# The offset convolution reads the queries from PSUM, and ScalarE's copies of the queries move behind the GELU and the offsets' tanh

## The chip, the cores and the metric

One Trainium2 chip, 8 cores. Each core works alone on 2 of the 16 images; all run the same program on the same weights. The metric is the time of one launch on the device in microseconds (us), that of the slowest core. Engines are named as the profile names them: PE (TensorE, matmuls), DVE (VectorE), ACT (ScalarE), POOL (GpSimd) and SP (SyncE, which issues the DMAs here).

## What is computed

One block of a vision model on 16 images of 256 channels and 16x16 pixels. A deformable attention comes first; a soft mixture of experts follows.

```python
xn = layernorm_c(_ln_c(x)) * ln_g + ln_b             # 4 windows of 8x8 an image
q = einsum('bgihw,goi->bgohw', xn, wq)               # queries
o = gelu(conv(q, off_w1, stride 4, 6x6 taps, one filter a channel) + off_b1)
offsets = tanh(einsum('bchw,oc->bohw', o, off_w2)) * 4
vgrid = grid + offsets                               # 2x2 keys a window and group
kv = grid_sample_bilinear(xn, vgrid);  k = wk kv;  v = wv kv
pos = query_grid - vgrid                             # for the position bias
bias = relu(relu(sign(pos) * log1p(|pos|) @ w1 + b1) @ w2 + b2) @ w3 + b3
x = x + out_w (softmax(q k + bias) v) + out_b
t = _ln_t(tokens(x));  logits = rms(t) . rms(slot_embeds)
slots = softmax(logits, tokens) t;  processed = gelu(slots @ w1) @ w2   # 8 experts x 128 slots
x = t + softmax(logits, slots) processed
```

## The kernel before, in words

Each engine has its own hand-written list of steps (small functions called in a fixed order), and semaphores tie the lists together: a step waits for a count and its last instruction raises one. Nothing is reordered, so what stands behind a waiting instruction on its engine waits too.

The work around the change is the start of the program. SP issues eight loads at once (L304 to L311): the two images `xs`, four parts of the small operands, the slot embeddings and `w1`. DVE normalises the pixels (L476 to L489) into `xn_tok`. PE transposes them (`normed_channels`, L1272), ACT applies gain and bias (`normed`, L952, out `xn_ch`), and PE makes the queries of each image with four matmul records (`queries`, L1281) in `ps_q[0]` and `ps_q[1]`, banks 2 and 3. ACT copies them to `q` in SBUF (`queries` of ACT, L940). DVE's `offset_conv(m)` makes, for each of 4 keys, the product of a 5x5 patch of `q` and the taps (`L522`, four instructions of 100 elements an image, out `h`, which is `h1` used as scratch), and sums 25 products each (`L528`, out `conv_sum`).

From there the chain is short and narrow. ACT: GELU (L962, `off_act`). PE: the offsets by group (L1289, in bank 0). ACT: tanh (L966, `th_g`). DVE: `key_positions` (L543, L549, L554, L556), then `offsets` (L536, `off_exp`). ACT loads the table of Ln (L945), takes the logarithm (L983), and loads the table of tanh (L945). DVE's `positions` (L583, L588, L592) writes `pos_in`. PE makes the sampling offsets from `off_exp` (L1297) and, once `pos_in` is there, the first layer of the position bias (`layer1`, L1349 and L1350); ACT's first relu (L997, out `h`) follows. Between `offset_conv` and `key_positions` DVE has one large step, `norm_gain` (L504, 1024 elements).

PE's list has filler matmuls on zeros in it, `keep_clock(n)` (L1266): six behind the queries, four behind L1289, four behind L1297, two behind the first `layer1` steps. POOL, meanwhile, prepares the weights of the bias net (`bias_weights`, `bias_weights_by_block`, L363 to L374, 512 elements each, and `bias_row`, L383 to L396, on 32 partitions), and then waits for `pos_in` to spread it (`spread_positions`, L347).

Later the program is one long run of PE work: the bias layers, the attention, and from about a third of the span on the mixture of experts in products of high and low parts (L1255). `h1` buffers, `h2` buffers and a ring of four PSUM banks couple the engines.

Of the kernel before, what the change touches and what calls it, by code (L numbers as in the profile page):

```python
# [26 lines left out]
IMAGES = BATCH // CORES  # L27
# [3 lines left out]
TOK = 256  # L31
# [5 lines left out]
PATCHES = 4  # L37
KEYS = 4
WIN = 8
# [88 lines left out]
def alike(n):  # L128

    return sum((i in BIAS_ON_DVE) == (n in BIAS_ON_DVE) for i in range(n + 1))  # L130
# [18 lines left out]
def program(nc, x, small, w1, w2, slot_embeds, out):  # L149

    TERMS = ((0, 0), (1, 0), (0, 1))
    with ExitStack() as scope:
        def sem(name):
            return scope.enter_context(nc.semaphore(name))
# [10 lines left out]
        def col(name):  # L165
            first, end = COLS[name]
            return cols[:, first:end]
# [40 lines left out]
        with ExitStack() as early_scope:  # L208
            def at(name, shape, dt=F32):
                return sb(name, shape, dt, early_scope)  # L210
# [5 lines left out]
            q = at("q", [P, TT * P])  # L216
# [32 lines left out]
        ps_normed, ps_q, ps_grp = banks[0:2], banks[2:4], banks[0][:, 0:PJ]  # L249
# [19 lines left out]
        g = type("Signals", (), {n: sem(n) for n in names.split()})  # L269
# [30 lines left out]
        with nc.Block() as block:  # L300
# [164 lines left out]
            def _(dve):  # L465
# [46 lines left out]

                def offset_conv(m):

                    dve.wait_ge(g.q_ready, m + 1)
                    part = slice(PATCHES * m, PATCHES * m + PATCHES)
                    qv = q[:].rearrange("p (n y x) -> p n y x", n=IMAGES * PATCHES, y=WIN)[:, part]
                    taps = col("off_w1").rearrange("p (y x) -> p y x", y=OFF_K)
                    for key in range(KEYS):
                        r, s = key // 2, key % 2  # L520
                        tap = taps[:, 1 - r:1 - r + TAP, 1 - s:1 - s + TAP]
                        dve.tensor_tensor(prod[:, part, key].rearrange("p n (y x) -> p n y x", y=TAP),  # L522
                                          qv[:, :, 3 * r:3 * r + TAP, 3 * s:3 * s + TAP],
                                          tap.unsqueeze(1).broadcast_to([P, PATCHES, TAP, TAP]), ALU.mult)\
                            .then_inc(g.prod_ready, 1)
                    dve.wait_ge(g.prod_ready, KEYS * (m + 1))
                    keys = slice(PATCHES * KEYS * m, PATCHES * KEYS * (m + 1))
                    dve.tensor_reduce(conv_sum[:, keys], prod[:, part].rearrange("p n k t -> p (n k) t"), axis=AX_X,  # L528
                                      op=ALU.add).then_inc(g.conv_ready, 1)
# [272 lines left out]

                norm()
                offset_conv(0)
                offset_conv(1)
                norm_gain()
                key_positions()
# [130 lines left out]
            def _(act):  # L938
                def copy(dst, src, **kw):
                    return act.activation(dst, src, ACT.Copy, **kw)  # L940

                def load_table(function, i):

                    act.wait_ge(g.warm_ready, 1)
                    act.activation(warm[:, i + 1:i + 2], warm[:, 0:1], function)  # L945

                def normed(m):
                    act.wait_ge(g.xnT_ready, m + 1)
                    act.wait_ge(g.early, 16)
                    for h in range(HALVES):  # L950
                        part = slice(h * TOK, (h + 1) * TOK)
                        act.activation(xn_ch[:, m, part], ps_normed[m][:, part], ACT.Identity,  # L952
                                       bias=col("ln_b_ch")[:, h:h + 1], scale=col("ln_g_ch")[:, h:h + 1])\
                            .then_inc(g.xn_ch_ready, 1)

                def queries(m):
                    act.wait_ge(g.q_ps_ready, m + 1)
                    copy(q[:, m * TOK:(m + 1) * TOK], ps_q[m][:, 0:TOK]).then_inc(g.q_ready, 1)

                def offset_gelu():  # L960
                    act.wait_ge(g.conv_ready, IMAGES)
                    act.activation(off_act[:], conv_sum[:], ACT.Gelu, bias=col("off_b1")).then_inc(g.off_act_ready, 1)  # L962

                def offset_tanh_by_group():
                    act.wait_ge(g.grp_ready, 1)
                    act.activation(th_g[:].rearrange("p (t k w) -> p t k w", t=TT, w=2),  # L966
                                   ps_grp.rearrange("p (t w k) -> p t k w", t=TT, w=2), ACT.Tanh)\
                        .then_inc(g.th_g_ready, 1)
# [148 lines left out]
                load_table(ACT.Gelu, 0)  # L1117
                normed(0)
                normed(1)
                queries(0)  # L1120
                queries(1)
                offset_gelu()
                offset_tanh_by_group()
                load_table(ACT.Ln, 1)
                position_log()
                load_table(ACT.Tanh, 2)
# [115 lines left out]
            def _(pe):  # L1242
                ALL = slice(None)

                def tile(i, width=P):
                    return slice(i * width, (i + 1) * width)
# [109 lines left out]
                def layer2(n):  # L1356
                    pe.wait_ge(g.h1_ready, n + 1)
                    ps = ps_h2[n % 2]
                    if n == 0:

                        pe.wait_ge(g.q_ready, IMAGES)
                        pe.wait_ge(g.th_g_ready, 1)
                        pe.wait_ge(g.b2_rows_done, 1)
                        pe.wait_ge(g.b2_sum_done, 1)
                    elif n >= 2:
                        pe.wait_ge(g.h2_dve_ready if n - 2 in BIAS_ON_DVE else g.h2_act_ready, alike(n - 2))

                    pe.matmul(ps.rearrange("p (j m) -> p j m", m=P), b2_sum[:],  # L1368
                              b2_rows[:].unsqueeze(1).broadcast_to([BLOCK, KEYS, P]), start=True, stop=False)
                    for j in range(KEYS):  # L1370
                        last = pe.matmul(ps[:, tile(j)], h1[:, n % 2, tile(j)], col("cpb_w2"), start=False, stop=j == KEYS - 1)  # L1371
                    last.then_inc(g.h2_ps_ready, 1)
# [152 lines left out]
                layer1(1)  # L1525
                keep_clock(2)
                layer2(0)
                layer1(2)
                layer2(1)
                layer1(3)  # L1530
                samples()
                layer2(2)
                layer1(4)
                layer2(3)
# [204 lines left out]
```

## Time and profile before

| | us |
|---|---|
| median of 3 runs | 211.77 (211.09 to 212.22) |
| the profiled execution, its own time | 211.3 |
| its span, slowest core (core 2) | 209.5 |
| spans of the 8 cores | 206.9 to 209.5 |
| PE busy on core 2 | 194.2 (93%) |
| DVE, ACT, POOL busy | 118.0, 95.1, 80.6 |

The span runs from a core's first to its last instruction. The time of an execution is 1.8 us over the longest span. Rows of the timeline below give start, duration, engine, line of the kernel, operation, output and inputs with their shapes, and how often it comes in the row; in brackets stands the idle time of the engine just before it and what ended that. A PE record's end is modelled and neighbours overlap. PEclk is the TensorE clock that was granted, 1.00 for 2.4 GHz and 0.50 for 1.2 GHz.

### The profile page before, as it was taken

To read this page: it belongs to the slowest core of one execution; us is meant where nothing else is said; L and a number is where in the kernel's file an instruction comes from. 1 tells how busy PE (TensorE), PEld (TensorE's weight loads), DVE (VectorE), ACT (ScalarE), POOL (GpSimd) and SP (SyncE) were. 2 spreads that over 40 slices of the span, in tenths; PEclk is the share of its full clock that TensorE was granted. 3 is DMA by queue.
4 is the path that set the end of the run, shared out by engine and by line. 5 is a ranking of instruction groups with operands and counts; after the bars stand their busy time and mean duration, and the time that the engine had idled before them with its cause. 6 is when DMAs were issued, how large, how long until landed. Compare 5 with 4: busy or idle time off the path is not lost.

```text
span 209.5 us, 3124 instructions; the slowest of 8 cores (206.9 to 209.5 us)
## 1 busy us (share of the span) xinstructions
PE 194.2 (93%) x1165; PEld 162.9 (78%) x1165; DVE 118.0 (56%) x233; ACT 95.1 (45%) x189; POOL 80.6 (38%) x79
## 2 busy tenths in 40 slices
PE   7256999999999999989999999999999999999994
PEld 5133678677677886879889887889899888999994
DVE  2449862889989799657714627909661212222251
ACT  2041777655465379752332517597630331312240
POOL 2196229947246100442742404004170333444400
PEclk9958599999999999999999999999999999999999
DMA  5997000051000000000000000000001000000001
GB/s 120 274 270 218 20 0 3 0 150 55 0 0 0 0 3 0 0 2 3 2 0 3 2 0 0 3 0 0 0 3 50 0 3 0 0 0 3 0 0 50
DMA packets 4062, 6.48 MB, mean 31 GB/s; under 512 B 208, under 2 KB 3408, under 8 KB 4048
## 3 DMA queue, kind: packets, MB, share of 16 engines
q1 hardware_dynamic: 4048, 6.29, 10.8%
q8 instruction: 9, 0.15, 0.3%
q14 instruction: 5, 0.04, 0.1%
HBM read 5.76 MB, written 0.52 MB: 30 GB/s over the span
## 4 chain that ended last, share of the span: by engine, by line
PE 77%; DVE 9%; DMA 3%; ACT 3%; POOL 3%; issue 2%; SPq 0%; ACTq 0%; DVEq 0%; POOLq 0%
PE bank L1255 58%; PE bank L1371 4%; DMA xs<-x 3%; PE bank L1455 2%; PE bank L1446 2%; PE bank L1368 2%; PE bank L1266 2%; DVE h L522 1%; DVE xn_tok L489 1%; PE bank L1436 1%; DVE xn_f L698 1%; POOL disp_hi L347 1%; PE bank L1297 1%; PE bank L1354 1%; DVE bias L630 1%
## 5 line engine op out<-in xcount | busy, mean ns | idle before, releaser
L357 POOL TENSOR_TENSOR hidden_lo<-h_f,hidden_hi 128x512 fp32r<-128x512 f32 x32 | 41.5, 1298 | 80.8 <-DVE hidden_hi L777 80.8
L777 DVE CAST hidden_hi<-h_f 128x512 fp32r<-128x512 f32 x32 | 21.5, 674 | 48.4 <-ACT h_f L1086 48.2
L1086 ACT ACTIVATE h_f<-bank,col_rec 128x512 f32<-128x512 f32 x32 | 21.8, 689 | 53.0 <-PE bank L1255 51.4
L1255 PE MATMUL bank<-comb_hi,hidden_hi 128*128 128x256 f32 x128 | 36.9, 288 | 0.7 <-issue 0.7
L1255 PE MATMUL bank<-comb_lo,hidden_hi 128*128 128x256 f32 x128 | 36.2, 283 | 0.0
L1255 PE MATMUL bank<-comb_hi,hidden_lo 128*128 128x256 f32 x128 | 36.2, 283 | 0.0
L1255 PE MATMUL bank<-z_hi,disp_hi 128*128 128x512 f32 x64 | 25.8, 403 | 0.3 <-issue 0.3
L1255 PEld LDWEIGHTS bank<-comb_hi,hidden_hi 128*128 128x128 f32 x128 | 24.4, 191 | 1.1 <-POOL hidden_lo L357 0.9
L1255 PE MATMUL bank<-z_hi,disp_lo 128*128 128x512 f32 x64 | 25.2, 393 | 0.0
L1255 PE MATMUL bank<-z_lo,disp_hi 128*128 128x512 f32 x64 | 25.2, 393 | 0.0
L1255 PEld LDWEIGHTS bank<-comb_hi,hidden_lo 128*128 128x128 f32 x128 | 24.5, 191 | 0.2
L1255 PEld LDWEIGHTS bank<-comb_lo,hidden_hi 128*128 128x128 f32 x128 | 24.5, 191 | 0.0
L1371 PE MATMUL bank<-small_operands,h 128*128 128x128 f32 x128 | 18.5, 288 | 0.0
L1371 PEld LDWEIGHTS bank<-small_operands,h 128*128 128x128 f32 x128 | 15.5, 191 | 3.9 <-issue 3.9
L339 POOL TENSOR_TENSOR h<-h,small_operands 128x512 f32<-128x512 f32 x11 | 12.0, 1101 | 10.3 <-ACT h L1003 10.3
L1266 PE MATMUL bank<-blank 128*128 128x512 f32 x33 | 13.2, 552 | 1.5 <-POOL blank L427 1.5
L1255 PEld LDWEIGHTS bank<-z_hi,disp_hi 128*128 128x128 f32 x64 | 12.0, 188 | 3.1 <-issue 0.7
L1255 PEld LDWEIGHTS bank<-z_lo,disp_hi 128*128 128x128 f32 x64 | 12.0, 187 | 2.8
L1255 PEld LDWEIGHTS bank<-z_hi,disp_lo 128*128 128x128 f32 x64 | 12.1, 188 | 2.1
L630 DVE TENSOR_REDUCE bias<-h 128x8 f32<-128x512 f32 x16 | 10.3, 675 | 4.7 <-POOL h L339 4.7
L997 ACT ACTIVATE h<-bank,small_operands 128x512 f32<-128x512 f32 x16 | 11.0, 684 | 3.1 <-PE bank L1350 1.9
L1266 PEld LDWEIGHTS bank<-blank 128*128 128x128 f32 x33 | 8.6, 273 | 4.1 <-POOL blank L427 1.5
(175 smaller groups left out, 374.6 us busy)
## 6 DMA issues: line engine op xcount, KB each, us to landing
w_in<-w SPq DMA_DIRECT2D x2, 1024.0 KB, 11.8
logits<-slot_embeds SPq DMA_DIRECT2D x1, 1024.0 KB, 17.0
small_operands<-small SPq DMA_DIRECT2D x1, 842.5 KB, 11.1
small_operands<-small SPq DMA_DIRECT2D x1, 602.5 KB, 9.0
xs<-x SPq DMA_DIRECT2D x2, 256.0 KB, 4.9
out<-xs SPq DMA_DIRECT2D x4, 128.0 KB, 1.7
small_operands<-small SPq DMA_DIRECT2D x1, 385.0 KB, 17.5
small_operands<-small SPq DMA_DIRECT2D x1, 212.5 KB, 4.5
```

What stands on the lines that cost most here:

```text
L339: pool.tensor_tensor(buf, buf, col("cpb_w3").unsqueeze(1).broadcast_to([P, KEYS, P]), ALU.mult)\
L357: pool.tensor_tensor(lo, h_f[:, i % 2], hi.bitcast(F32), ALU.subtract).then_inc(g.h_lo_ready, 1)
L630: dve.tensor_reduce(bias[:, TILES * m + t, :, 2 * pair:2 * pair + 2], h2[:, n % H2_BUFS].rearrange("p (j i m) -> p j i m", j=KEYS, i=2), a ...
L777: dve.tensor_copy(h_p[s % 2][0][:, fh * BANK:(fh + 1) * BANK], h_f[:, i % 2]).then_inc(g.h_hi_ready, 1)
L997: act.activation(h1[:, n % 2], ps_pre[n % 2], ACT.Relu, bias=col("cpb_b1")).then_inc(g.h1_ready, 1)
L1086: act.activation(h_f[:, i % 2], ring_bank("up", p, i)[:], ACT.Gelu, scale=col_rec[:, p, i // 2:i // 2 + 1])\
L1255: last = pe.matmul(ps, stationary[u], moving[v], start=first and i == 0 and j == 0, stop=final and i == len(steps) - 1 and j == len(TERMS) ...
L1266: pe.matmul((ring[RING_BANKS - 1] if bank is None else bank)[:], blank[:, 0:P], blank[:], start=True, stop=True)
L1368: pe.matmul(ps.rearrange("p (j m) -> p j m", m=P), b2_sum[:], b2_rows[:].unsqueeze(1).broadcast_to([BLOCK, KEYS, P]), start=True, stop=False)
L1371: last = pe.matmul(ps[:, tile(j)], h1[:, n % 2, tile(j)], col("cpb_w2"), start=False, stop=j == KEYS - 1)
L1446: last = pe.transpose(ps[:, tile(e)], dispT[:, 4 * half + e, tile(t)], ident)
L1455: last = pe.transpose(ps[:, e * TOK + t * P:e * TOK + (t + 1) * P], logits[:, t, tile(2 * k + e)], ident)
```

## The change

`offset_conv` reads `ps_q[m]` in PSUM and waits for PE's queries (`q_ps_ready`) instead of ACT's copy (`q_ready`). In ACT's list, the copies go behind the GELU and behind the tanh by group. `layer2(0)`, whose bank is that of the queries, waits for the convolution as well.

```diff
                 def offset_conv(m):
 
-                    dve.wait_ge(g.q_ready, m + 1)
+                    dve.wait_ge(g.q_ps_ready, m + 1)
                     part = slice(PATCHES * m, PATCHES * m + PATCHES)
-                    qv = q[:].rearrange("p (n y x) -> p n y x", n=IMAGES * PATCHES, y=WIN)[:, part]
+                    qv = ps_q[m][:, 0:TOK].rearrange("p (n y x) -> p n y x", n=PATCHES, y=WIN)
...
                 normed(1)
+                offset_gelu()
                 queries(0)
+                offset_tanh_by_group()
                 queries(1)
-                offset_gelu()
-                offset_tanh_by_group()
                 load_table(ACT.Ln, 1)
...
                         pe.wait_ge(g.q_ready, IMAGES)
+                        pe.wait_ge(g.conv_ready, IMAGES)
                         pe.wait_ge(g.th_g_ready, 1)
```

DVE's list at the convolution, old rows with - and new ones with +; `bank` is a PSUM bank, here that of the queries:

```order
 L489 TENSOR_SCALAR xn_tok<-xs,mv,rstd 128x256 [waits rstd_ready]
-L522 TENSOR_TENSOR h<-q,small_operands 128x4x25 [waits q_ready]
-L522 TENSOR_TENSOR h<-q,small_operands 128x4x25 x3
+L522 TENSOR_TENSOR h<-bank,small_operands 128x4x25 [waits q_ps_ready]
+L522 TENSOR_TENSOR h<-bank,small_operands 128x4x25 x3
 L528 TENSOR_REDUCE conv_sum<-h 128x16 [waits prod_ready]
```

The eight multiplies keep their place; their first input and what the first of each four waits for are others.

ACT's list from the normed channels to the table of Ln:

```order
 L952 ACTIVATE xn_ch<-bank,small_operands 128x256 [waits early,xnT_ready]
 L952 ACTIVATE xn_ch<-bank,small_operands 128x256
-L940 ACTIVATE q<-bank 128x256 [waits q_ps_ready] x2
 L962 ACTIVATE off_act<-conv_sum,small_operands 128x32 [waits conv_ready]
+L940 ACTIVATE q<-bank 128x256 [waits q_ps_ready]
 L966 ACTIVATE th_g<-bank 128x32 [waits grp_ready]
+L940 ACTIVATE q<-bank 128x256 [waits q_ps_ready]
 L945 ACT_TABLE_LOAD
 L945 ACTIVATE warm<-warm 128x1 [waits warm_ready]
```

One copy now stands between GELU and tanh, the other between tanh and the table load.

## Rows read from the trace of the kernel before

**Rows 1.** Spans and mean granted clock of each core.

```profile
core 2: 209.5 us, clock 0.967
core 3: 208.5 us, clock 0.967
...
core 6: 207.1 us, clock 0.975
```

**Rows 2.** Timeline of ACT: first relu, core 2, then core 6.

```profile
27.29 0.69 ACT L997 ACTIVATE h<-bank,small_operands 128x512 f32<-128x512 f32 x1 [1.86 <-PE bank L1350]
...
24.80 0.69 ACT L997 ACTIVATE h<-bank,small_operands 128x512 f32<-128x512 f32 x1 [0.89 <-PE bank L1350]
```

**Rows 3.** Chain that ended last, core 2: start us, us, what.

```profile
15.22 0.39 ACT q L940
15.64 2.04 DVE h L522 x4
```

**Rows 4.** Timeline of DVE, core 2: multiplies and sum of the second image.

```profile
18.20 0.86 DVE L522 TENSOR_TENSOR h<-q,small_operands 128x100 f32<-128x100 f32 x4
19.09 0.57 DVE L528 TENSOR_REDUCE conv_sum<-h 128x16 f32<-128x400 f32 x1
```

**Rows 5.** Timeline of POOL and DVE around the first multiply, core 2.

```profile
15.43 1.09 POOL L374 TENSOR_TENSOR cpb_w<-cpb_w,small_operands 128x512 fp32r<-128x512 f32 x1
...
15.64 1.00 DVE L522 TENSOR_TENSOR h<-q,small_operands 128x100 f32<-128x100 f32 x1 [2.26 <-ACT q L940]
```

**Rows 6.** Groups by line of DVE from 14 to 38 us, core 2: count | busy us, mean ns | idle before.

```profile
L601 DVE TENSOR_TENSOR kv_m<-bank,small_operands 128x256 f32<-128x256 f32 x2 | 0.7, 415 | 0.0
...
L549 DVE TENSOR_TENSOR xn_ch<-vg_m,small_operands 128x256 f32<-128x256 f32 x1 | 0.4, 426 | 0.0
```

**Rows 7.** Timeline of POOL and DVE from 36 to 38 us, core 2.

```profile
35.91 2.37 POOL L421 TENSOR_TENSOR w_lo<-w_in,w_hi 128x1024 fp32r<-128x1024 f32 x1
...
36.58 0.75 DVE L601 TENSOR_TENSOR kv_m<-bank,small_operands 128x256 f32<-128x256 f32 x2
```

**Rows 8.** Timeline of DVE around the offsets, core 2.

```profile
19.58 1.22 DVE L504 TENSOR_TENSOR xn_tok<-xn_tok,small_operands 128x1024 f32<-128x1024 f32 x1
20.96 0.19 DVE L543 SCALAR_TENSOR_TENSOR vg_m<-th_g,small_operands 128x32 f32<-128x32 f32 x1 [0.16 <-ACT th_g L966]
...
23.89 0.89 DVE L592 SCALAR_TENSOR_TENSOR pos_in<-xn_ch,small_operands,pos_in 64x256 fp32r<-64x256 f32 x2
```

**Rows 9.** Timeline of ACT: table of Ln and logarithm, core 2.

```profile
20.94 1.28 ACT L945 ACT_TABLE_LOAD   x1
...
22.34 0.40 ACT L983 ACTIVATE xn_ch<-xn_ch 128x256 f32<-128x256 f32 x1
```

**Rows 10.** Timeline of PE from the offsets to the first layer, core 2.

```profile
20.16 0.53 PE L1289 MATMUL bank<-off_act,small_operands 128*128 128x32 f32 x2 [2.00 <-ACT off_act L962]
...
22.66 2.07 PE L1297 MATMUL bank<-off_exp,small_operands 128*128 128x256 f32 x4
...
26.24 0.63 PE L1349 MATMUL bank<-pos_in,cpb_w 128*128 128x512 f32 x1
```

**Rows 11.** Windows, PE: stretch, us, busy, PEclk, DMA, GB/s; core 2, then 6.

```profile
20.30:27.00 6.70, 6.59 (x16) 0.50 0.07 26
...
19.30:22.60 3.30, 2.16 (x10) 1.00 0.27 111
```

**Rows 12.** Timeline of PE and ACT, core 6.

```profile
15.60 2.93 PE L1266 MATMUL bank<-blank 128*128 128x512 f32 x6
19.47 0.38 PE L1289 MATMUL bank<-off_act,small_operands 128*128 128x32 f32 x2 [0.94 <-ACT off_act L962]
...
24.09 0.46 PE L1349 MATMUL bank<-pos_in,cpb_w 128*128 128x512 f32 x1 [0.21 <-DVE pos_in L592]
...
19.89 0.20 ACT L966 ACTIVATE th_g<-bank 128x32 f32<-128x32 f32 x1 [0.56 <-PE bank L1289]
```

**Rows 13.** Timeline of PE, core 3: fillers behind the queries.

```profile
16.18 2.68 PE L1266 MATMUL bank<-blank 128*128 128x512 f32 x6
```

## The prediction

> **What bounds the kernel now.** I read the spans of the cores first. They differ by 2.6 us although all do the same work, the slowest being core 2 with 209.5 [rows 1]. Next I looked for the place from which they no longer differ. The first relu of the bias net starts at 27.29 on core 2 and at 24.80 on core 6 [rows 2]; from there to the end of the span it is 182.2 us on the one and 182.3 on the other. So the program behind the first relu is one rigid piece that PE bounds, and whatever is saved before it moves the end by as much. The loads that this piece needs are issued at the start and wait for nothing in this stretch, and I take them as landed: the DMA share is 0.07 from 20.3 us on [rows 11].
>
> The chain of waits then says what sets the start. On core 2 it goes through ACT's copy of the queries (15.22), the multiplies of the first image (15.64, 2.04 us for four) and the rest of the convolution [rows 3], then GELU, offsets and tanh, whose result DVE reads at 20.96 [rows 8]. The second image's four multiplies, of the same shape, take 0.86 us [rows 4]. Why do the first take 2.04? POOL's long multiply L374 runs from 15.43 to 16.52, and DVE's first multiply, started at 15.64, ends at 16.64, 0.12 behind it [rows 5]. It waits for POOL. Both its inputs are in SBUF. Where DVE multiplies with one input in PSUM (L601), POOL's L421 runs over all of it and nothing is held: two of them fit in 0.75 us [rows 7], 415 ns each, against 426 for L549 with both inputs in SBUF and POOL idle [rows 6].
>
> The third thing is PE's clock. On core 2 it is at 0.50 from 20.3 to 27.0 us [rows 11], after PE sat idle for 2.00 us until L1289 [rows 10]. PE's sampling offsets then take 2.07 us, the fillers follow, and L1349 starts at 26.24, though `pos_in` was complete at 24.78 [rows 8, 10]. On core 6 the clock was at 1.00 in that stretch [rows 11], and L1349 waited for DVE's `pos_in` instead [rows 12].
>
> **The change, part by part, on core 2.**
>
> *The copy leaves the chain.* The multiplies can start when PE is done, where the copy starts now, at 15.22 instead of 15.64: 0.42 us.
>
> *The first four multiplies.* With one input in PSUM POOL does not hold them, and they take the 0.86 of the second image: 2.04 - 0.86 = 1.18 us. Their own price in PSUM has no row for these short runs of five. Nearest are 415 ns in PSUM against 426 in SBUF, so -11 ns each; the upper bound is that every element costs as in that row with nothing fixed, 1.6 ns, and that a run of five costs a row of eight: 60 elements, 97 ns each, 0.8 us for eight. I take 0, as the row with the same engine, operation and kind of input has it.
>
> The Trainium skill speaks against the change here. "VectorE: DVE Perf Modes", section on the TRN2 errata, gives an instruction of this engine 58 fixed cycles from SBUF and 120 from PSUM, at 0.96 GHz. By it the eight multiplies would cost 65 ns more each, an estimate of 0.5 us in all, and the sum would be 209.3. The trace does not agree: 415 ns against 426 for the same shape.
>
> *GELU* thus starts 1.60 earlier, about 18.10. PE's six fillers behind the queries end at 18.16 on core 2 (2.00 idle before 20.16), and L1289 would come at 18.56, so they don't hold it there.
>
> *Offsets and tanh.* With the idle time of PE cut from 2.00 to 0.4 us I expect the clock to stay at 1.00. From L1289 to DVE's reading it takes 0.80 on core 2 and 0.62 to the end of tanh on core 6 [rows 8, 10, 12], some 0.15 less. DVE's L543 comes at 20.96 - 1.60 - 0.15 = 19.21. DVE's large step L504 moves with the convolution: 17.98 to 19.20. It ends just in time, and has two SBUF inputs, so one of POOL's short steps can hold it. That costs 0 to 1.09 (the long step of [rows 5]); POOL's steps there work on 32 partitions, so I take 0.
>
> *The copy of image 0 between GELU and tanh* costs nothing: 0.39 us of ACT while PE works on L1289 for 0.53 and its start [rows 10]. Without that cover it would cost up to 0.39. *The copy of image 1 between tanh and table* is a real price. The table load starts at 20.94, 0.02 before DVE reads tanh's result, and the logarithm follows the table [rows 8, 9]. The copy takes 0.39 [rows 3]; how far it overlaps its neighbour no row here shows, so its price lies between 0.2 and 0.39, and I take 0.28, near the middle: +0.28 on logarithm, positions and `pos_in`, which ends at 24.78 - 1.75 + 0.28 = 23.31. The second table, for tanh, moves with it. *The added wait* of `layer2(0)` is free: the convolution is over some 8 us ahead. `q` itself is first read by the scores, far behind.
>
> *The clock.* With PE at full rate L1349 follows `pos_in` by 0.2 at most (PE was idle 0.21 before it on core 6), and the relu follows L1349 by 0.71 [rows 2, 12]: 23.31 + 0.2 + 0.71 = 24.22 instead of 27.29. The branch over L1297 is no later than on core 6, where it doesn't bound.
>
> Core 2 gains 3.1 us: 0.42 + 1.18 + 0.15 - 0.28, and 1.60 that the half clock took between `pos_in` and relu. Its span becomes 206.4.
>
> **Another core becomes the slowest**, and there the fillers cap the gain. On core 3 they end at 18.86 [rows 13], and L1289 can't start much before, say 18.7. DVE reads at 18.7 + 0.62 = 19.3, and the relu comes 4.7 (core 6: 24.80 less 20.1) + 0.28 later, at 24.3: a span of 206.6. Core 6: fillers to 18.53 at half rate [rows 12], and a slow L1289, relu at about 24.1, span 206.4, a gain of 0.7 only. So the slowest goes from 209.5 to 206.6. The profiled execution becomes 211.3 - 2.9 = 208.4; the median of the runs stands 0.5 above that execution, so 208.8 to 208.9. I say **208.8**.
>
> **The rivals.**
>
> *A. The clock still falls* on the core that ends last, as PE keeps an idle stretch of 1 us behind the four fillers (waiting for `off_exp`) and a short one before L1349. For it: core 3's mean clock is 0.967 too, as low as core 2's [rows 1]. Against: core 6 has the same idle stretches, and keeps its clock [rows 11]. Then only 1.60 comes through on core 2, less 0 for the copy, as `pos_in` has 1.46 of room there: 209.7 profiled, **210.1**.
>
> *B. The multiplies from PSUM are dearer*, by 60 to 100 ns each: 0.5 to 0.8 on the chain where fillers don't hide it, **209.3**. Only short runs could make it so; the 415 speaks against.
>
> *C. POOL holds the multiplies all the same*, through the taps, which stay in SBUF: then the first ends 0.12 behind POOL's L374 wherever it starts, and nothing is gained: **211.7**. L601 also has its second input in SBUF and was not held.
>
> *D. Slower: the clock falls further on.* `pos_in` is 0.28 later behind tanh, so PE idles longer ahead of L1349. If the clock falls there, the bias layers behind the first relu, where PE is busy throughout, run at half rate. A stretch as long as core 2's 6.7 us costs up to 3.35 on the rigid piece: 208.8 + 3.4 = **212.2**. It decides against the change when over 6 us past the relu run at 0.50. Against: core 6 goes through the same steps, waits for `pos_in` too [rows 12], and has a span of 182.3 from its relu on, like core 2.
>
> **How the numbers follow.** Forecast 0.63, A 0.17, B 0.08, C 0.07, D 0.05. About 0.5% (1.06 us) is what a measurement of this kernel can tell from no change, so faster means below 210.7. Forecast and B lie below it, most of A too: 0.63 + 0.08 + 0.15 = 0.86. Same: C, and 0.02 each of A and D, 0.11. Slower: the rest of D, 0.03. The range reaches down 0.9 from the forecast for a slowest core that the fillers don't hold, and up over B and most of A, with a held L504: 207.9 to 210.5.
>
> **What would show it.** The first multiply at PE's end, four in about 0.9 us on both images while POOL's L374 runs; L1289 right behind the fillers on several cores; the table of Ln 0.3 behind tanh; L1349 waiting for `pos_in` on all cores and PEclk 1.00 from about 19 us; the spans of the cores within 1.8 us. Still 182.2 to 182.4 us from the first relu to the end. Multiplies of over 350 ns under POOL's work, a PEclk of 0.50 beyond 20 us on the slowest core, or a longer rigid piece would make it wrong.

## The result, and the profile after

The change takes 208.92 us, the median of 4 runs (208.73 to 208.98), against 211.43 for the kernel before beside it (210.53 to 212.22). The ratio is 0.9892, 95% interval 0.9863 to 0.9921. The forecast was 208.8. Against 211.43 that is a gain of 2.5 us, where the forecast had 3.0 against its 211.77. The profiled execution took 208.87; its slowest core is again core 2.

The spans of the changed kernel, which answer to [rows 1]; core, span, mean granted clock:

```profile
core 2: 207.1 us, clock 0.975
core 3: 206.1 us, clock 1.000
core 4: 205.0 us, clock 0.983
...
core 6: 206.8 us, clock 0.975
```

The chain that ended last, core 2, from 13 us on; start us, us, what. It answers to [rows 3]:

```profile
14.15 2.23 PE bank L1281 x8
16.37 2.86 PE bank L1266 x6
19.23 0.28 PE bank L1289 x2
...
19.53 0.20 ACT th_g L966
19.73 0.28 ACT q L940
...
20.02 1.28 ACT L945
```

The convolution is gone from the chain. From the queries it goes straight over PE's six fillers (L1266, 16.37 to 19.23) to L1289, then over tanh and ACT's copy of image 1, 0.28 us, to the table of Ln. DVE's timeline of the same core, for [rows 4, 8] (`bank` is the PSUM bank of the queries):

```profile
15.24 0.77 DVE L522 TENSOR_TENSOR h<-bank,small_operands 128x100 f32<-128x100 f32 x4 [1.84 <-PE bank L1281]
16.04 0.57 DVE L528 TENSOR_REDUCE conv_sum<-h 128x16 f32<-128x400 f32 x1
16.53 0.76 DVE L522 TENSOR_TENSOR h<-bank,small_operands 128x100 f32<-128x100 f32 x4
17.32 0.57 DVE L528 TENSOR_REDUCE conv_sum<-h 128x16 f32<-128x400 f32 x1
17.81 1.23 DVE L504 TENSOR_TENSOR xn_tok<-xn_tok,small_operands 128x1024 f32<-128x1024 f32 x1
19.76 0.33 DVE L543 SCALAR_TENSOR_TENSOR vg_m<-th_g,small_operands 128x32 f32<-128x32 f32 x1 [0.73 <-ACT th_g L966]
```

The four multiplies of each image take 0.77, where those of the first image took 2.04 and those of the second 0.86. POOL works all the while, for [rows 5]:

```profile
14.33 1.04 POOL L372 TENSOR_TENSOR cpb_w<-cpb_w,small_operands 128x512 fp32r<-128x512 f32 x1
15.45 1.09 POOL L374 TENSOR_TENSOR cpb_w<-cpb_w,small_operands 128x512 fp32r<-128x512 f32 x1
...
18.20 1.31 POOL L393 TENSOR_SCALAR b_rows<-b_rows,small_operands 32x128 fp32r<-32x128 f32 x1
```

The first multiply starts under L372, and three run under L374; none is held. PE's timeline, core 2, for [rows 10]:

```profile
16.30 2.93 PE L1266 MATMUL bank<-blank 128*128 128x512 f32 x6
19.03 0.47 PE L1289 MATMUL bank<-off_act,small_operands 128*128 128x32 f32 x2
...
21.60 1.13 PE L1297 MATMUL bank<-off_exp,small_operands 128*128 128x256 f32 x4 [0.88 <-DVE off_exp L536]
...
24.00 0.46 PE L1349 MATMUL bank<-pos_in,cpb_w 128*128 128x512 f32 x1 [0.35 <-DVE pos_in L592]
```

And windows of PE on that core, for [rows 11]; stretch, its length, busy, PEclk, DMA share, GB/s:

```profile
16.40:19.70 3.30, 3.30 (x9) 0.50 0.73 252
19.80:27.00 7.20, 5.97 (x28) 1.00 0.05 20
```

L1297 takes 1.13 instead of 2.07, and L1349 waits for `pos_in`, not for fillers. The clock is at 1.00 from 19.8 on. Ahead of that, under the fillers, it is at 0.50, and this is what put the fillers into the chain. ACT's timeline, core 2, for [rows 2, 9]:

```profile
17.92 0.32 ACT L962 ACTIVATE off_act<-conv_sum,small_operands 128x32 f32<-128x32 f32 x1 [2.72 <-DVE conv_sum L528]
...
19.53 0.20 ACT L966 ACTIVATE th_g<-bank 128x32 f32<-128x32 f32 x1 [1.02 <-PE bank L1289]
19.63 0.38 ACT L940 ACTIVATE q<-bank 128x256 f32<-128x256 f32 x1
20.02 1.28 ACT L945 ACT_TABLE_LOAD   x1
...
24.72 0.69 ACT L997 ACTIVATE h<-bank,small_operands 128x512 f32<-128x512 f32 x1 [0.89 <-PE bank L1350]
```

From the first relu (24.72) to the end of the span it is 182.4 us, as before.

**What POOL still holds.** The same wait stands once more on the chain, ahead of the queries, and the change does not touch it. L489 normalises the second image from one SBUF tensor, with two values a partition. Its last instruction ends about 0.15 behind POOL's L365, on core 2 before the change (first two lines) and, by the chain above, after it (third line):

```profile
11.25 2.14 DVE xn_tok L489 x2
11.97 1.26 POOL L365 TENSOR_TENSOR small_operands<-small_operands,cpb_w 128x512 f32<-128x512 f32 x1
...
12.06 1.36 DVE xn_tok L489
```

In the timelines of the change the pair takes 2.02 on six cores and 1.03 on cores 4 and 7, where POOL's operands landed later and its steps start later. The queries end 8.0 behind the second image's first statistics on the six and 7.0 on the two. No run here removes this wait.

**A measure that leaves out when the images arrive.** The second image lands between 6.6 and 8.7 us, in another order of the cores in each execution, so spans of a core from two executions don't compare well. I read from each core's timeline the start of the second image's first statistics (third L476), the ends of the queries (last L1281), of the convolution (last L528) and of tanh by group (L966), and the start of the first relu (first L997). The table has the steps between them in us, least and most of the eight cores of the profiled execution; then the mean from the end of the queries to the relu, and the mean of the whole from L476 to L997. The whole includes L489, held on some cores and not on others, so the mean from the queries on is the cleaner of the two. The four kernels under "The fillers" below (`change_again` and those with fewer fillers) ran on a chip whose cores 4 to 7 took 184 to 185 us behind the relu instead of 182.3, so of their times only those of cores 0 to 3 are compared, without one execution of the kernel before at 222.9.

| kernel | queries to convolution | to tanh | to relu | queries to relu, mean | L476 to relu, mean |
|---|---|---|---|---|---|
| before | 3.30 to 4.51 | 1.11 to 1.26 | 4.71 to 6.57 | 10.45 | 18.05 |
| change | 1.52 to 1.53 | 1.11 to 1.84 | 4.98 to 5.27 | 8.07 | 15.84 |
| psum_input_alone | 1.93 to 1.94 | 1.11 to 1.42 | 4.71 to 4.97 | 7.86 | 15.72 |
| sbuf_input_in_change | 2.63 to 3.92 | 1.11 to 1.34 | 4.98 to 6.21 | 9.26 | 17.15 |
| before_nine_fillers | 3.30 to 4.44 | 1.11 to 1.12 | 4.71 to 6.04 | 9.52 | 17.26 |
| second_copy_late | 1.51 to 1.53 | 1.12 to 1.85 | 4.71 to 4.72 | 7.62 | 15.64 |
| change_three_fillers | 1.52 to 1.53 | 1.11 to 1.34 | 4.98 to 6.19 | 8.03 | 15.92 |
| late_copy_three_fillers | 1.52 to 1.53 | 1.11 to 1.34 | 4.71 to 7.42 | 8.63 | 16.49 |
| change_no_fillers | 1.52 to 1.53 | 1.12 to 1.34 | 4.98 to 7.20 | 9.02 | 16.61 |
| late_copy_moved_fillers | 1.52 to 1.53 | 1.11 to 1.34 | 4.71 to 5.37 | 7.69 | 15.59 |

### The profile page after: what moved, and what is told of

It is laid out like the page before. It is cut to its first block, busy times and chain, and to the rows that moved or that the text cites. A ratio compares the mean times of both kernels' runs of the same rounds, so it can differ in the third digit from the quotient of the medians.

```text
span 207.1 us, 3125 instructions; the slowest of 8 cores (205.0 to 207.1 us)
## 1 busy us (share of the span) xinstructions
PE 192.9 (93%) x1165; PEld 162.2 (78%) x1165; DVE 117.1 (57%) x233; ACT 94.7 (46%) x189; POOL 82.2 (40%) x79
## 4 chain that ended last, share of the span: by engine, by line
PE 78%; DVE 8%; ACT 4%; DMA 3%; POOL 3%; issue 2%; SPq 0%; ACTq 0%; DVEq 0%; POOLq 0%
PE bank L1255 59%; PE bank L1372 4%; DMA xs<-x 3%; PE bank L1266 2%; PE bank L1456 2%; PE bank L1447 2%; PE bank L1369 2%; DVE xn_tok L489 1%; PE bank L1437 1%; DVE xn_f L698 1%; PE bank L1281 1%; POOL disp_hi L347 1%; PE bank L1354 1%; DVE bias L630 1%; PE bank L1394 1%
## 5 line engine op out<-in xcount | busy, mean ns | idle before, releaser
L1086 ACT ACTIVATE h_f<-bank,col_rec 128x512 f32<-128x512 f32 x32 | 21.8, 689 | 52.9 <-PE bank L1255 51.3
L1266 PE MATMUL bank<-blank 128*128 128x512 f32 x33 | 12.6, 532 | 1.5 <-POOL blank L427 1.5
L997 ACT ACTIVATE h<-bank,small_operands 128x512 f32<-128x512 f32 x16 | 10.9, 683 | 2.1 <-PE bank L1372 1.2
L1266 PEld LDWEIGHTS bank<-blank 128*128 128x128 f32 x33 | 8.3, 264 | 4.0 <-POOL blank L427 1.5
```

Of the source, the lines that this page charges most:

```text
L997: act.activation(h1[:, n % 2], ps_pre[n % 2], ACT.Relu, bias=col("cpb_b1")).then_inc(g.h1_ready, 1)
L1086: act.activation(h_f[:, i % 2], ring_bank("up", p, i)[:], ACT.Gelu, scale=col_rec[:, p, i // 2:i // 2 + 1])\
L1266: pe.matmul((ring[RING_BANKS - 1] if bank is None else bank)[:], blank[:, 0:P], blank[:], start=True, stop=True)
```

## The experiments

The theory: the input's place in PSUM frees the multiplies from POOL; that, and PE's clock, which stays up when the convolution is short, are the gain; starting at the queries in PSUM, without the copy, gives 0.42, and the copy in its new place takes 0.28; the fillers cap what comes through. The rivals: the shorter chain (no copy) is what pays; the multiplies were slow for another reason; the clock doesn't matter.

**The PSUM input alone** (`psum_input_alone`). Against the kernel before:

```diff
-                    qv = q[:].rearrange("p (n y x) -> p n y x", n=IMAGES * PATCHES, y=WIN)[:, part]
+                    qv = ps_q[m][:, 0:TOK].rearrange("p (n y x) -> p n y x", n=PATCHES, y=WIN)
...
                         pe.wait_ge(g.q_ready, IMAGES)
+                        pe.wait_ge(g.conv_ready, IMAGES)
```

> The kernel before with one edit: the multiplies read the queries in PSUM, but still wait for ACT's copies, which stay ahead of the GELU. My theory: the input's place alone brings most of the gain. The first four multiplies take 0.8 us instead of 2.0 to 2.5, so the GELU comes about 1.2 us after-less than before; the start stays at the copy's end (0.42 lost against the change), but the fillers that held L1289 back by 0.65 in the change now hold it by 0.2 at most, and the table of Ln starts right behind tanh (0.28 won). So I expect 208.7 to 209.1, no slower than the change (208.92), ratio to before 0.987 to 0.990. Rival (the copy's removal from the chain is what pays): 210.5 or more, ratio over 0.995.

Measured: 208.45 us, ratio 0.9887 (0.9873 to 0.9902), on the side of the theory and somewhat below its range, which began at 208.7. A second time beside the change, on one chip (`psum_input_alone_again`):

> The PSUM input alone, beside the change on one chip. The relu comes 15.8 us behind the second image's first statistics on nearly every core, against 15.6 to 16.35 in the change: so the same time or 0.2 to 0.4 less than the change, 208.3 to 208.9. If the change's early start and moved copies were worth their 0.42 on the core that ends last, it would be 0.4 slower, 209.2.

208.25, ratio 0.9881 (0.9859 to 0.9903), the change beside it (`change_third`) 208.65, 0.9891 (0.9868 to 0.9914):

> The change once more, because the four runs with fewer fillers shared a chip on which cores 4 to 7 ran long: 208.6 to 209.0, ratio 0.987 to 0.991. The first relu comes 15.6 us behind the second image's first statistics where L1289 does not wait for fillers and up to 16.35 where it does.

The input's place by itself brings as much as the whole change; the intervals overlap. The other edit does what it should at first: the convolution ends 1.94 behind the queries here and 1.52 in the change, 0.42 apart. This is given back in two places: 0.27 between tanh and relu (4.71 against 4.98) and, where fillers stand in the way, in front of L1289 (to tanh up to 1.84 in the change and 1.42 here). From the queries to the relu the mean is 7.86 here and 8.07 in the change; in the runs beside each other it is 7.96 and 7.91, so neither is ahead for sure. ACT's timeline of core 0 shows the order of before with the short convolution; the copies are done long ahead of the GELU, and the table follows tanh at once:

```profile
14.25 0.38 ACT L940 ACTIVATE q<-bank 128x256 f32<-128x256 f32 x1
15.41 0.38 ACT L940 ACTIVATE q<-bank 128x256 f32<-128x256 f32 x1 [0.78 <-PE bank L1281]
17.35 0.32 ACT L962 ACTIVATE off_act<-conv_sum,small_operands 128x32 f32<-128x32 f32 x1 [1.55 <-DVE conv_sum L528]
18.24 0.20 ACT L966 ACTIVATE th_g<-bank 128x32 f32<-128x32 f32 x1 [0.56 <-PE bank L1289]
18.45 1.28 ACT L945 ACT_TABLE_LOAD   x1
```

**The same start, but an input in SBUF** (`sbuf_input_in_change`). The multiplies take the normed channels, which are ready by then, in place of the queries; the offsets are computed from other data:

```diff
-                    qv = ps_q[m][:, 0:TOK].rearrange("p (n y x) -> p n y x", n=PATCHES, y=WIN)
+                    qv = xn_ch[:, m, 0:TOK].rearrange("p (n y x) -> p n y x", n=PATCHES, y=WIN)
```

> The change with one edit: the multiplies take their first input from the normed channels in SBUF instead of the queries in PSUM (same shape, same start, same waits), so the convolution sums other data and the output is not the reference's. Theory (POOL holds a multiply with two SBUF inputs): one or two of the first four last about 1.1 us each, until 0.12 us behind POOL's L372 or L374, the convolution ends 1 to 2 us later than in the change, and the time is 209.8 to 211.3. Rival (the multiplies were slow for another reason, as their coming first after an idle stretch): four multiplies take 0.8 us as in the change, and the time is 208.9.

Measured: 210.03, inside the range of the theory, ratio 0.9965 (0.995 to 0.998); 1.1 us of convolution are back on seven cores and 2.4 on core 6. DVE on core 6 (the third line is the third and fourth multiply together):

```profile
14.58 0.59 DVE L522 TENSOR_TENSOR h<-xn_ch,small_operands 128x100 f32<-128x100 f32 x1 [1.85 <-PE bank L1281]
...
15.09 1.09 DVE L522 TENSOR_TENSOR h<-xn_ch,small_operands 128x100 f32<-128x100 f32 x1
...
16.10 1.32 DVE L522 TENSOR_TENSOR h<-xn_ch,small_operands 128x100 f32<-128x100 f32 x2
```

and POOL, same core:

```profile
14.01 1.04 POOL L371 TENSOR_TENSOR small_operands<-small_operands 128x512 f32<-128x512 f32 x1
15.00 1.06 POOL L372 TENSOR_TENSOR cpb_w<-cpb_w,small_operands 128x512 fp32r<-128x512 f32 x1
16.14 1.16 POOL L374 TENSOR_TENSOR cpb_w<-cpb_w,small_operands 128x512 fp32r<-128x512 f32 x1
```

L371 ends at 15.05 and the first multiply at 15.17; L372 at 16.06, the second at 16.18; L374 at 17.30, the last at 17.42. Three times the multiply ends 0.12 behind POOL. The one between (third) slipped in before L374 and took 0.25. So POOL's operation holds a multiply with both inputs in SBUF. The same start and the same neighbours, with only the input's place changed back, bring the wait back. How many are hit depends on where POOL is when they start: on core 6 L489 had not been held, so the multiplies came while POOL still had three long steps to do.

**The clock alone** (`before_nine_fillers`), against the kernel before:

```diff
                 queries(1)
-                keep_clock(6)
+                keep_clock(9)
```

> The kernel before with nine fillers instead of six behind the queries, nothing else. It tells the clock's share apart from the convolution's. Theory: PE idles 0.7 to 1.3 us less ahead of L1289, PEclk stays at 1.00 from 20 us on, L1349 then waits for pos_in on all cores, and the slowest span falls to 207.5 to 208.3, the time to 209.5 to 210.2, ratio 0.991 to 0.996, with the convolution as slow as before. Rival (the clock does not matter on the chain, the convolution alone does): 211.4, ratio 1.000.

Measured: 209.55, ratio 0.9948 (0.993 to 0.9967). The convolution is as slow as before (3.30 to 4.44), but from tanh to relu it is 4.71 on seven cores and 6.04 on core 1, so L1349 did not wait for `pos_in` on all cores as expected. PE on the slowest core, core 2:

```profile
16.36 2.70 PE L1266 MATMUL bank<-blank 128*128 128x512 f32 x9
20.23 0.38 PE L1289 MATMUL bank<-off_act,small_operands 128*128 128x32 f32 x2 [1.17 <-ACT off_act L962]
22.57 1.13 PE L1297 MATMUL bank<-off_exp,small_operands 128*128 128x256 f32 x4 [0.97 <-DVE off_exp L536]
...
24.84 0.46 PE L1349 MATMUL bank<-pos_in,cpb_w 128*128 128x512 f32 x1 [0.21 <-DVE pos_in L592]
```

So three more matmuls on zeros are worth half a per cent by themselves: the half clock of [rows 11] was a cost, about 1.1 us of the 211. It cannot be added to the convolution's part as it stands, because both edits act on the same stretch; the change keeps the clock up behind tanh as well, with no idle stretch left between the fillers and L1289 on any core of its first profile.

**The copy between tanh and the table** (`second_copy_late`), against the change:

```diff
                 offset_tanh_by_group()
-                queries(1)
                 load_table(ACT.Ln, 1)
...
                 offset_tanh()
+                queries(1)
                 bias_h1(0)
```

> The change with the copy of image 1 moved on, from between tanh and the table of Ln to behind the tanh of the sampling offsets, ahead of the first relu, where ACT is idle. Theory (the copy costs 0.28 us of chain): the table of Ln starts 0.02 behind tanh, pos_in ends 3.85 us behind tanh's end instead of 4.13, and the time is 208.6, ratio to before about 0.987. Rival (hidden): 208.9.

Measured: 208.23, ratio 0.988 (0.9866 to 0.9894), and again beside the change (`second_copy_late_again`):

> The copy of image 1 behind the sampling offsets' tanh: 0.28 below the change on each core, 208.2 to 208.6.

208.19, ratio 0.9878 (0.9854 to 0.9902). From tanh to relu it is 4.71 on all eight cores of the first run, against 4.98: the 0.27 of the copy. In the second run it is 4.70 to 4.75 on seven cores and 5.45 on core 6, whose second image landed first, so "on each core" was too much. The first time is 0.4 below the 208.6 expected. Both times lie below the change's, but the intervals of the ratios overlap, so the traces show the 0.27 and the times do not. It is the fastest kernel of this study, level with the PSUM input alone.

**The fillers.** How many of the six fillers behind the queries does the change need? The change as it is (`change_again`), beside three kernels with fewer:

> The change as it is, on the chip of the runs beside it: 208.6 to 209.0, ratio to before 0.987 to 0.991; on cores where the clock comes up late, L1289 waits for the fillers and starts over 1 us behind the end of the convolution, on the others 0.5.

211.09 there, outside the range; L476 to relu 15.97 in the mean and queries to relu 7.95, near its other two profiles (15.84 and 15.65; 8.07 and 7.91). With three fillers behind the queries instead of six (`change_three_fillers`), with three and the late copy (`late_copy_three_fillers`), and with none (`change_no_fillers`):

```diff
                 queries(1)
-                keep_clock(6)
+                keep_clock(3)
```

> The change with three fillers instead of six behind the queries. Theory (the fillers cap the gain on the slow cores): L1289 starts 0.49 us behind the convolution's end on every core, which wins up to 0.65 on the cores that end last, if the clock stays up: 208.2 to 208.5. Rival (the fillers are needed for the clock): PEclk is 0.50 in part of 19 to 25 us on some of the cores, their first relu comes 1 to 2.5 us later, and the time is 209.5 or more.

> The change with three fillers and with the copy of image 1 behind the tanh of the sampling offsets. If both are independent: 0.28 us below the run with three fillers alone, 207.9 to 208.2, the fastest of all. If the clock needs the fillers: as that run, 209.2 or more.

> The change without any fillers between the queries and L1289. Theory: PE is idle for some 2 us there, as in the kernel before, and the clock falls again or comes up late on several cores, so the convolution's gain is there but the relu comes late: 209.3 to 210.3. Rival (the clock has nothing to do with them): as with three fillers, 208.3.

Times: 210.83 (ratio 0.9852, 0.9805 to 0.9899), 211.75 with no ratio, and 211.59 (0.9918, 0.9888 to 0.9948). The kernel before took 213.34 on that chip, so times and ratios of all eight cores say little here, and no gain over the change shows in a time. The longest span of cores 0 to 3, which took 182.2 to 182.5 behind the relu, does compare:

| kernel | longest of cores 0 to 3: median (least to most), executions |
|---|---|
| before | 208.7 (208.3 to 209.3), 15 |
| change, six fillers (`change_again`) | 206.3 (206.1 to 206.9), 8 |
| `change_three_fillers` | 207.1 (206.2 to 207.7), 6 |
| `late_copy_three_fillers` | 206.9 (205.8 to 207.9), 8 |
| `change_no_fillers` | 207.2 (206.2 to 208.1), 13 |

Fewer fillers thus make these cores slower, by some 0.6 to 1.0 us, where the theory of three had hoped for up to 0.65 less; with the late copy the spread is too wide to be sure. The traces say why. L1289 waits less or not at all for fillers: to tanh it is 1.34 at most instead of 1.84. But PE runs at half rate further on in some cores, and from tanh to relu it is up to 6.19, 7.42 and 7.20. PE on core 0 with three fillers and the late copy:

```profile
16.18 1.65 PE L1266 MATMUL bank<-blank 128*128 128x512 f32 x3
18.27 0.60 PE L1289 MATMUL bank<-off_act,small_operands 128*128 128x32 f32 x2 [0.44 <-ACT off_act L962]
...
20.98 2.08 PE L1297 MATMUL bank<-off_exp,small_operands 128*128 128x256 f32 x4 [0.24 <-DVE off_exp L536]
22.49 2.27 PE L1266 MATMUL bank<-blank 128*128 128x512 f32 x4
24.56 0.63 PE L1349 MATMUL bank<-pos_in,cpb_w 128*128 128x512 f32 x1
```

and the window on it (stretch, length, busy, PEclk, DMA share, GB/s):

```profile
18.60:25.30 6.70, 6.46 (x16) 0.50 0.09 35
```

The fillers again stand in front of L1349, at half rate, as in the kernel before. In the mean over the cores, from the queries on, the three-filler change is level with the change (8.03 against 7.95 beside it), the one with the late copy is 1.0 later than `second_copy_late` (8.63 against 7.62), and without fillers it is 1.1 later (9.02). The mean hides the core that ends last, which the time follows: with three fillers the longest way from the queries to the relu is 8.83, with six 8.35. So on balance the fillers pay, though they stand in the way of L1289.

Last, fillers moved from ahead of L1289 to behind it (`late_copy_moved_fillers`), against `second_copy_late`:

```diff
-                keep_clock(6)
+                keep_clock(4)
                 offsets()
-                keep_clock(4)
+                keep_clock(7)
```

> As second_copy_late, with four fillers instead of six ahead of L1289 and seven instead of four behind it. Theory: the cap in front of L1289 falls by up to 0.65 and the three more fill the 1 us in which PE waits for off_exp, so that the clock stays: 207.8 to 208.2. Rival: on cores where the clock comes up late, four are too few and seven at half rate delay L1297: 209 or more, with PEclk 0.50 beyond 20 us.

208.48, ratio 0.9884 (0.9861 to 0.9908): no gain over `second_copy_late` beside it, so the theory's 207.8 to 208.2 was missed, and not the 209 of the rival either. To tanh it is at most 1.34, but to relu 5.18 to 5.37 on three cores; on one of these, core 7, PEclk is 0.50 up to 21.8 us, as the rival had said.

## Why the prediction held, and where a step of it failed

The forecast was 208.8 and the result 208.92, inside the range. The main mechanism held, but the step on PE's fillers failed, and with it the span of the slowest core: 206.6 was forecast and 207.1 measured. That the time still came within 0.12 is luck, as the last item shows.

- *The rigid piece* behind the first relu: 182.3 to 182.4 us on all cores of the change. Right.
- *The copy leaves the chain*, 0.42: the convolution ends 1.52 behind the queries with that edit and 1.94 without. Right. The price of the copy behind tanh, 0.28, is 0.27. Right too. But the fillers eat the 0.14 that remains, and the prediction did not foresee that moving the input alone would do as well as both edits.
- *The first four multiplies*, 1.18: 2.04 became 0.77, so 1.27. The second image's 0.86 became 0.77 too, and is 0.86 to 0.87 again on seven cores of `sbuf_input_in_change`; that this 0.1 was lost to POOL's short steps is likely from the timelines, but not shown by a run. The price of PSUM, taken as 0 with up to 0.8 as a bound, is nothing: four fit in 0.77. The Trainium skill's 58 against 120 fixed cycles ("VectorE: DVE Perf Modes", the TRN2 errata) would by the prediction's estimate have made the change 209.3; by that rule the multiplies from PSUM should be 65 ns longer, an estimate too, and the trace has them no longer than those from SBUF that nothing held: 0.25 to 0.26 us each in the change, and 0.25 to 0.26 for the two of the second image that I looked at in the kernel before.
- *PE's fillers on core 2.* This step failed. The prediction took the time at which they end, 18.16, from the old trace and let L1289 start at 18.56. In the new profile the clock on core 2 came up only at 19.8, the fillers ended at 19.23, and L1289 started at 19.03, 0.65 later than it could have; from the convolution to tanh it is 1.84, where cores that nothing holds have 1.11. Being held this long had been forecast for cores 3 and 6 alone. Core 3, forecast as the slowest with 206.6, was not held (1.11) and took 206.1; core 2, forecast at 206.4, stayed the slowest with 207.1. When the clock comes up differs from one execution to the next on one core (core 2: 16.9 in the kernel before, 19.8 here, about 17 in `change_third`, the same kernel), so a number read on core 2 could not be carried over; the worst case, all six at half rate, had to be taken for it. That gives L1289 at about 19.0, the end of tanh 0.7 later, the relu 4.98 behind that and 182.4 to the end, 207.1, as measured. Two signs that were named missed for the same reason: PEclk 1.00 from about 19 us (19.8), and spans within 1.8 us of each other (2.1).
- *The clock stays up* behind tanh: on all eight cores 4.98 to 5.27 to the relu, and L1349 waits for `pos_in`. Right, and the run with nine fillers shows by itself what this is worth. The reason given, a shorter idle stretch, is only part of it: in the kernel before, PE idled 1.47 ahead of L1289 on core 4 and its L1297 kept the full rate (1.13), while with 1.06 on core 1 and 1.19 on core 3 it took 2.07 and 2.08. Rival A did not occur on any core of this execution.
- *L504 held by POOL*, 0 to 1.09, taken as 0: it took 1.23. Right. What happened is the other way round (below).
- *From span to median.* The median was put 0.4 to 0.5 above the profiled execution; it is 0.05 above. This made up for the slowest span's 0.5, and nothing in the argument earned it: the gain itself was put at 3.0 and is 2.5.

Rival B (dear PSUM) and C (multiplies held all the same) fell with the first profile, D with the rigid piece. `sbuf_input_in_change` shows what C would have looked like.

## What to carry to other kernels

Where DVE takes several times its usual time for an operation with its inputs in SBUF, lay POOL's timeline beside it. If it ends just behind one of POOL's and one of two inputs lies in PSUM anyway, as the queries did here, read it there before shortening the chain around it. Before cutting a wait on PE's path, check what fillers stand in its queue and at which clock they run on the worst core; a number from one core's trace does not hold for the next execution. And a copy taken off one end of a chain must not be put between two links further down: the place where its engine idles was three steps later.

## What the runs showed of the hardware

- The hold works in both directions. In the change, on core 2, POOL's L393 took 1.31 us instead of 0.76: it began at 18.20, under L504 (17.81 to 19.04, two inputs in SBUF), and ended 0.47 behind it. In the kernel before, L396 under L504 took 1.24 on core 0, against 0.45 on core 2, where it did not run under it. Neither cost anything, as POOL then waits for `pos_in`.
- A multiply that starts before POOL's operation is not held (0.25 us for the third on core 6 of `sbuf_input_in_change`), one that starts under it is held to its end and 0.12 more. L489, with one input tensor, is held too, to 0.15 behind POOL's end.
- PE's clock, at 0.50 or 1.00, changed at different times of the program on each core and in each execution. In the kernel before it fell to 0.50 after an idle stretch of 2.00 us on core 2; with three more fillers in that stretch it fell on one core of eight (core 1, after 2.14 us idle). The length of the idle stretch does not sort the cores by itself: with nine fillers core 7 idled 1.85 and kept the clock, in the kernel before core 1 idled 1.06 and lost it. No run fixes what exactly it takes, and this stays open.
- A PEclk of 1.00 has to be checked against the matmuls under it: in `change_no_fillers` core 3 shows 1.00 from 18 to 25 us and a mean of 1.000, yet its L1297 took 2.07, as at half clock, and not 1.13.
